# The order of minimum and maximum in two GpSimd clamps of a decoder layer

**Profile.** One profiled execution on the slowest core, in us unless ns is written; L12 is line 12 of the kernel. 1 busy time (PEld: TensorE's weight loads), 2 busy tenths in 40 slices (PEclk: granted clock), 3 DMA queues, 4 the chain that ended last, 5 costly groups with the idle time before them and its releaser, 6 DMA issues. The chain is left out here.

```text
span 1721.3 us, 23881 instructions
## 1 busy us (share of the span) xinstructions
PE 1592.8 (93%) x7916; PEld 989.3 (57%) x7930; DVE 954.1 (55%) x1847; ACT 884.9 (51%) x1994; POOL 1146.8 (67%) x1003
## 2 busy tenths in 40 slices
PE   5988999999999999999999999999999999999974
PEld 3555666666665666566655666566655666565532
DVE  5214465656566465656566565656566566656522
ACT  2551455555655455545555455545655465545532
POOL 2120696669757786769667787769667876766663
PEclk9896899999999999999999999999999999999996
DMA  7220000000000000000000000000000000000000
GB/s 175 87 59 1 0 8 23 8 7 1 7 23 13 7 8 23 7 14 7 1 23 13 7 7 22 7 14 7 1 23 13 7 7 7 8 13 8 7 19 6
DMA packets 59477, 30.15 MB, mean 18 GB/s; under 512 B 39644, under 2 KB 55004, under 8 KB 59356
## 3 DMA queue, kind: packets, MB, share of 16 engines
q1 hardware_dynamic: 59356, 28.63, 6.2%
HBM read 26.12 MB, written 2.23 MB: 16 GB/s over the span
## 5 line engine op out<-in xcount | busy, mean ns | idle before, releaser
L1080 DVE TENSOR_REDUCE pmax<-p_mx 128x1 f32<-128x402 f32 x1024 | 546.7, 570 | 396.1 <-PE p_mx L1361 380.9
L639 POOL TENSOR_TENSOR acc<-acc,probs 128x512 f32<-128x512 f32 x512 | 638.5, 1277 | 92.1 <-ACT probs L873 89.8
L873 ACT ACTIVATE probs<-p_sc 128x512 f32<-128x512 f32 (+1 forms) x832 | 470.3, 599 | 406.6 <-PE p_sc L1379 402.8
L1388 PE MATMUL p_pv<-probs,kv 128*64 128x512 f32 (+1 forms) x1664 | 386.4, 601 | 0.0
L1378 PE MATMUL p_sc<-Q,K 128*128 128x512 f32 (+1 forms) x832 | 369.7, 444 | 12.3 <-ACT probs L873 10.1
L1361 PE MATMUL p_mx<-K,Q 128*128 128x402 f32 x1024 | 331.2, 373 | 13.0 <-DVE pmax L1080 9.5
L1379 PE MATMUL p_sc<-Q,K 128*128 128x512 f32 (+1 forms) x832 | 329.8, 396 | 0.0
L1361 PEld LDWEIGHTS p_mx<-K,Q 128*128 128x128 f32 x1024 | 185.7, 191 | 184.7 <-issue 109.2
L1388 PEld LDWEIGHTS p_pv<-probs,kv 128*64 128x64 f32 (+1 forms) x1664 | 108.3, 137 | 207.7 <-issue 182.7
L608 POOL TENSOR_TENSOR ps<-ps,s_inv 128x512 f32<-128x512 f32 x96 | 119.6, 1246 | 148.0 <-DVE s_inv L989 147.6
L1378 PEld LDWEIGHTS p_sc<-Q,K 128*128 128x128 f32 (+1 forms) x832 | 154.3, 185 | 74.8 <-ACT probs L873 34.0
(11 more groups left out here) (204 smaller groups left out, 1747.8 us busy)
## 6 DMA issues: line engine op xcount, KB each, us to landing
sums<-r_dram SPq DMA_DIRECT2D x64, 128.0 KB, 2.9
kv_in<-in_ctx_dram SPq DMA_DIRECT2D x8, 384.0 KB
x_in<-in_x_dram SPq DMA_DIRECT2D x8, 256.0 KB, 3.4
out_dram<-xn SPq DMA_DIRECT2D x8, 256.0 KB, 2.2
qm<-in_L_ffn_w_gate_dram SPq DMA_DIRECT2D x2, 512.0 KB, 4.6
probs<-in_L_xattn_Wq_dram SPq DMA_DIRECT2D x8, 128.0 KB, 2.3
probs<-in_L_xattn_Wo_dram SPq DMA_DIRECT2D x8, 128.0 KB, 2.4
ctxT<-in_L_xattn_Wq_dram SPq DMA_DIRECT2D x8, 128.0 KB, 2.2
```

The costliest lines, as they stand in the source:

```text
L639: pool.tensor_tensor(a[:, cs], a[:, cs], probs[:, slot(b, q, t), cs], ALU.add).then_inc(add_pool[s], 1)
L873: act.activation(probs[0:m, slot(b, q, t), s * QC:(s + 1) * QC], p_sc[0:m, s, :], ACT.Exp).then_inc(p_ready[s], 1)
L1080: dve.tensor_reduce(pmax[q % 2][:, c // 4, c % 4:c % 4 + 1], m_bank("mx", b, q, c)[:, 0:CH], AX.X, ALU.max).then_inc(m_out[M_BANK["mx", b, ...
L1388: ins = pe.matmul(p_pv[s * DC:(s + 1) * DC, :], kv[bp][0:m, t, 0:DC], probs[0:m, slot(b, q, t), s * QC:(s + 1) * QC], start=t == 0, stop=t ...
```

**Old kernel.**

| what | before |
|---|---|
| time, median of 3 runs | 1722.52 us (1722.33 to 1724.34) |
| the profiled execution's own time | 1723.03 us |
| its span in the trace | 1721.3 us |
| mean granted TensorE clock | 0.973 |
| PE busy | 1592.8 us, 93% |
| DVE busy | 954.1 us, 55% |
| ACT busy | 884.9 us, 51% |
| POOL busy | 1146.8 us, 67% |

**Task.**

```python
def _quant_act(x):
    scale = jnp.maximum(jnp.max(jnp.abs(x), axis=-1, keepdims=True), EPS) / 127.0
    xq = jnp.clip(jnp.round(x / scale), -128.0, 127.0) * scale
    return x + jax.lax.stop_gradient(xq - x)

def bitlinear(x, w):
    return jnp.einsum('bsi,oi->bso', _quant_act(x), _quant_weight(w))

gate = jax.nn.sigmoid(bitlinear(x, w_gate))
up = bitlinear(x, w_up)
h = gate * up
return bitlinear(h, w_down)
```

**Patch.** Two lines of GpSimd's part of the feed-forward work are changed. Both instructions clamp in place to the range from `MAGIC - 128` to `MAGIC + 127`, with two operations and two constants. Before, the maximum with the lower bound comes first; after, the minimum with the upper bound comes first. The result is the same for every input, and the number and the order of instructions and all waits stay.

```diff
@@ -657,14 +657,14 @@
                         pool.tensor_scalar(xn3[:, tt, :], xn3[:, tt, :], f_s[:, 8 * tt + 1:8 * tt + 2], MAGIC, ALU.mult, ALU.add).then_inc(f_mult, 1)
                     for tt in range(TT):
                         pool.wait_ge(f_mult, at(f_mult, b, 1 + tt))
-                        ins = pool.tensor_scalar(xn3[:, tt, :], xn3[:, tt, :], MAGIC - 128.0, MAGIC + 127.0, ALU.max, ALU.min)
+                        ins = pool.tensor_scalar(xn3[:, tt, :], xn3[:, tt, :], MAGIC + 127.0, MAGIC - 128.0, ALU.min, ALU.max)
                     ins.then_inc(f_xq, 1)
                 if name in ("h0", "h1"):
                     tt = int(name[1:])
                     pool.wait_ge(f_chain, at(f_chain, b, HS_LINK[tt] + 5))
                     pool.tensor_scalar(hb[tt], hb[tt], f_s[:, 8 * tt + 6:8 * tt + 7], MAGIC, ALU.mult, ALU.add).then_inc(f_mult, 1)
                     pool.wait_ge(f_mult, at(f_mult, b, 3 + tt))
-                    pool.tensor_scalar(hb[tt], hb[tt], MAGIC - 128.0, MAGIC + 127.0, ALU.max, ALU.min).then_inc(f_hq, 1)
+                    pool.tensor_scalar(hb[tt], hb[tt], MAGIC + 127.0, MAGIC - 128.0, ALU.min, ALU.max).then_inc(f_hq, 1)
```

**After the run.** The kernel now needs 1.3% less time.

The changed kernel takes 1700.61 us (median of 4 runs, 1699.76 to 1701.85); the ratio to the kernel before is 0.9871, 95% interval 0.9854 to 0.9888, a gain of 1.3%. The profiled execution took 1701.85 us, its span is 1700.1 us. GpSimd's busy time fell from 1146.8 to 1096.2 us, TensorE's from 1592.8 to 1587.3 us. Every engine has the same instructions in the same order as before.

What follows compares the result with a forecast made beforehand. TensorE was taken to bound the loop, the clamp's chain the stretch after the last batch; 4.8 us at the end and most of the loop's 13.7 sum to about 18, so 1704.5 us, range 1700 to 1725.

Steps and rivals of the forecast that it cites:

- The price of the new order: On GpSimd, minimum first runs at the multiply-and-add's price; each h clamp loses 2.5 us, each x3 clamp about 0.6.
- The chance of 0.39 for no difference: Whole kernel: the time stays within 0.2%, at 1722.5 us, if GpSimd handles the pair alike in either order; chance 0.39.
- The end: After the last batch, where the clamp chain alone bounds: 1.2 us for x3, 1.1 for h0, 2.5 for h1, together 4.8.
- The loop: Over seven batches, TensorE's transposes wait 13.7 us behind the copy that waits for the clamp; most of that goes.
- 2.0 each: In the loop, TensorE's 13.7 us of waits behind the copy, spread over seven batches, are 2.0 us a batch.
- the sum of 18: Whole kernel: the gain at the end and in the loop together, about 18 us, giving 1704.5 us.
- The x3 clamps: GpSimd's x3 clamps each lose about 0.6 us; at the end they give 1.2 us.
- The other side: Rival on GpSimd: the pair costs the same in either order, and the time stays at 1722.5 us; chance 0.39.
- the new order is the dearer one: Rival on GpSimd: dearer by half of 3.63 us, some 4 us at the end, over 10 in the loop, 1738; chance 0.12.

Runs made afterwards that it cites:

- the thirteen forms tried later: The changed kernel with 39 extra GpSimd instructions behind all other work, running eleven pairs of operations and two single ones; 1784.73 us, not compared.

**Why the prediction was right.**

**The main cause.** GpSimd runs this instruction at 3.63 us on 128x1024 when the maximum comes first, and at 1.04 us when the minimum does. ScalarE's copy stood behind it, and TensorE's transposes behind the copy; h0's clamp also pushed GpSimd's next row-sum adds, and these h1's multiply and clamp. In the seven batches of the loop TensorE waited 13.7 us there before and 0.2 us after. With the clamp drawn out to 3.3 us again, by running it three times in the new order, the kernel took 1713.96 us against 1700.61, which shows that most of the gain comes from its length.

**The price of the new order.** The forecast took the price of the multiply-and-add, 1.12 us, as what a two-operation instruction on this tile can cost, and said that the rows couldn't tell whether the order would reach it. It did: 1.04 us for h and 0.40 for x3, 2.6 and 0.67 us less, where 2.5 and 0.6 were put in. The chance of 0.39 for no difference had its reason: nothing in the profile of before told a cheap pair from a dear one, and of the thirteen forms tried later ten are dear. So the chain behind the clamp was read from the trace, but that the new order is among the cheap pairs was a guess, and that it came true was luck. The measured time lies 3.9 us below the forecast and only 0.6 above the low end of its range; the terms that made it shorter than forecast are named below.

**The end.** Put at 4.8 us: 1.2 for x3, 1.1 for h0, 2.5 for h1. From the first x3 multiply of the last batch to the copy 3.25 us became 1.93, from h0's multiply to h1's 4.92 became 3.83, and from h1's multiply to its copy 4.86 became 2.28: 1.3, 1.1 and 2.6, together 5.0. That h0 would give only 1.1, since h1's scale isn't ready sooner, held; GpSimd now waits 1.59 us for that scale. The last eight matmuls added 0.84 us that weren't foreseen: they took 1.87 us at a granted clock of 0.50 (1.2 GHz) before and 1.03 us at 1.00 (2.4 GHz) after, where TensorE had gone from h0's matmuls to h1's transposes without the pause of 0.84 us that it made there before. That the missing pause raised the clock isn't shown: with the h clamps alone changed it was missing too, and the last eight matmuls took 1.86 us at 0.50. What raised it stays open. With the old order put back in the last batch alone, the stretch from the last x3 multiply to the last store went from 21.3 us to its old 26.9, and the kernel took 1704.1 us, 3.5 above the changed kernel's 1700.61.

**The loop.** Put at 13.7 us of TensorE's waits, of which most would go. All but 0.2 went, and the stretch became 17.0 us shorter. Two things were off. The waits were not "2.0 each": the loop's last batch had one of 5.54 us, and the six before it had 1.35 to 1.38 us each. In the last batch 5.37 us of it went, more than the 2.59 us that one clamp became shorter: six row-sum adds, 7.45 us in all, stood between h0's clamp and h1's multiply, so both clamps of the batch counted, as the forecast had it, and it didn't name the adds. And the sum had no term for the clock: after that long pause the granted clock was 0.54 for 6 us, and the 74 matmuls from h0's transposes on kept TensorE busy for 14.55 us, against 12.26 without the pause. Over the loop TensorE's busy time was 1208.3 us before and 1208.0 with each h clamp run three times, where the pause was 4.66 us; it was 1205.0 after the change, 1204.1 with the h clamps alone changed and 1203.8 with the old order in the last batch alone. So the long pause goes with 3.0 to 4.6 us more busy time. The 3.35 us and the 0.84 of the end, 4.2 together, are about what the sum of 18 lacks of the measured 21.9; it can't be told more closely, since the runs of each kernel spread over 2 us and more.

**The x3 clamps.** Counted at the end alone. With only the h clamps changed the loop stayed as short, 1256.5 us against 1257.7, and the kernel took 1700.21 us, not told apart from 1700.61; in the trace of the end TensorE's wait behind the copy of x3 was 10.1 us, against 8.7 with all clamps changed.

**The other side.** That the engine handles the pair alike in either order is refuted by 1.04 us against 3.63 on the same tile; that the new order is the dearer one, too.

**What to carry to other kernels.**

On GpSimd compare the ns per column of its instructions with each other: a pair of operations that costs a multiple of another on the same tile may have a cheaper order or form, and a trial behind all other work prices a dozen of them in one run. An engine at 67% busy can still set the time where it stands in a chain of copies and transposes, so price such an instruction by who waits for it. Look at what else stands in the engine's program order: here six adds carried the delay of one clamp on to the next. A pause of TensorE costs more than its length when the granted clock is low behind it, here 5.5 us of pause and 2.3 us of longer matmuls: look at the clock of the stretch that follows.

**What the runs showed of the hardware.**

GpSimd's TENSOR_SCALAR with constants has three prices here, worked out between 256 and 1,024 columns of f32 on 128 partitions: 0.83 ns a column for minimum-maximum ((1041 - 401) / 768), and as much for multiply-add, 2.50 for a single maximum ((2776 - 853) / 768), 3.33 for maximum-minimum ((3632 - 1072) / 768), which is the price of the other dear pairs as well. Why only some pairs are cheap, the runs don't show.

The Trainium skill, GPSIMD Engine Reference, § 3.1 Elementwise, says that a body of up to two operations is bound by the ports at 1.03 cycles an element, and § 1 Specifications gives the engine 1.2 GHz: an estimate of 0.86 ns a column. The cheap pairs agree, with 0.83 ns; the dear ones differ, four times as long, and there the measurement decides. The Trainium skill, FP8 and Floating Point Precision, § FP32 → FP8 Conversion, writes a clamp as minimum first and maximum second, on GpSimd also; it gives no time for it, and the 1.04 against 3.63 us here are a reason to keep that order.

TensorE's granted clock was 0.54 for the 6 us after a pause of 5.54 us in the loop, and 1.00 again in the 4.5 us after that; after the pauses of about 1.4 us the eight transposes took their usual 0.61 us.
